# Two max-score pairs ahead of the third key score in each step of an attention loop

## The chip, the cores and the metric

The kernel runs on one core of a Trainium2 chip. The engines that matter here are TensorE (PE in the profile; PEld is its weight load), VectorE (DVE), ScalarE (ACT), GpSimd (POOL) and the DMA queue of SyncE (SP). Each engine works through its own instructions in the order in which they were written and meets the others through semaphores. The metric is the time of one execution on the device in microseconds (us). A run gives several such times and one profiled execution.

## The reference

A block of 4 sequences of 512 tokens with 256 channels: layer norm, causal self-attention and cross-attention with 16 heads of 16 channels, whose outputs are added, an output projection with a tanh gate, a second layer norm, and a mixture of experts (one shared expert, 8 routed ones, two per token). What matters here is the attention:

```
att = einsum('bhqd,bhkd->bhqk', q, k) * scale          # causal, 512 x 512 per head
y   = einsum('bhqk,bhkd->bhqd', softmax(where(causal, att, -inf)), v)
attc = einsum('bhqd,bhkd->bhqk', qc, kc) * scale       # cross: all 512 x 512
y   = y + einsum('bhqk,bhkd->bhqd', softmax(attc), vc)
y   = y.transpose(0, 2, 1, 3).reshape(B, T, C) @ Wp + bp
```

The two softmaxes subtract the largest score of each query, so the scores are computed twice: once with queries in rows to find the maxima, and once with keys in rows for the exponentials.

## The kernel before

The program has three stages: projections (to about 127 us), attention (127 to about 505 us) and the experts (to the end). The attention runs over 4 batches of 4 groups of 4 heads, 16 groups in all. The first and the last batch are written out; the two between are a loop that runs twice. A group has 8 steps, numbered v = 0 to 7. Steps 0 to 3 are the four key tiles of 128 keys of the cross-attention, steps 4 to 7 those of the causal attention. A key tile of the causal attention meets only the queries from it on, so its rows are 512, 384, 256 and 128 columns long.

In one step PE does the following (names as they are used below):

- four **key scores** K1 to K4, one for each head of the group (`key_scores`, L1167 to L1177): keys in rows, up to 512 queries in columns, into a PSUM bank each. Two banks take turns (`b_bank`), so a key score waits until the exponential of the key score two before it is done (`exp_done`). In groups 2 and 3 of the last batch four banks take turns.
- two **max scores** M1 and M2 (`score_unit`, L1152 to L1165), for the group that comes two groups later: two heads each, queries in rows, 512 keys or, in steps 4 to 7, 128 to 512 keys with a causal mask added by a second matmul (L1164). Each has two banks of its own. It waits until DVE has taken the maximum of the same kind of max score of the step before (`a_maxed`). In the last two groups there are none.
- the **value products** V of the step two before (`times_values`, L1179 to L1191): four heads side by side in one bank, in float32.
- in some steps one more piece behind K4: the row maxima into rows (step 1), the sums of the values into rows (L1204, steps 2 and 6), and in the batches after the first the work on the batch before: its columns (L1212 in group 0 and L1230 in group 2, steps 3 and 4), its output projection (L1220, group 0, steps 5 and 7) and its router (L1237, group 2, step 5).

ACT does the four exponentials of a step in order (L541), a copy of the finished sums of the values before the fourth of steps 1 and 5 (L552), and behind the fourth what closes the step: the first half of the row maxima in step 1 (L518), the copy of the columns in steps 3 and 4 of groups 0 and 2 (L557), one DMA issue (L567). DVE takes the maximum of M1 and then of M2 (L713), and after them what the step has besides: the normalising of the sums in steps 2 and 6 (L729, L732), the residual behind the output projection, the second layer norm. POOL sets the diagonal of causal probabilities to zero (L1020).

The order on each engine is the order in which these functions are called in `attention_batch`, of which each engine has its own.

Of the kernel before, what the change touches and what calls it, by code (L numbers as in the profile page):

```python
# [38 lines left out]
G = 4  # L39
# [27 lines left out]
def build(nc, x, ctx_in, w_proj, w_cross, w_out, part_bias, row_params, Wg, Ws1, Ws3, Ws2, We1, We3, We2, out):  # L67
    with ExitStack() as ctx:
# [244 lines left out]
        def key_tile(v):  # L313

            y, j = (1, v) if v < QT else (0, v - QT)
            return y, j, (0 if y else P * j)

        def b_bank(b, g, h):

            if isinstance(b, int) and b == BATCH - 1 and g >= 2:  # L320
                return (B_BANK + h if h < 2 else A_BANK + h - 2), 4
            return B_BANK + h % 2, 2

        def a_unit(k):

            y, r = (1, k) if k < 8 else (0, k - 8)
            qt, pair = r // 2, r % 2
            return y, qt, pair, (SEQ if y else P * (qt + 1))
# [756 lines left out]
        def _(pe):  # L1085
# [68 lines left out]
            def score_unit(u, b, g, k):  # L1154

                y, qt, pair, keys = a_unit(k)
                pe.wait_ge(a_maxed, AMAX0 + 16 * u + k - 1)
                slot = A_BANK + 2 * (k % 2)
                for s in range(2):
                    h = 2 * pair + s  # L1160
                    mm = pe.matmul(ps[:, slot + s, 0:keys], stk[0:ROWS, g, 2 * y, h, P * qt:P * qt + P],  # L1161
                                   stk[0:ROWS, g, 2 * y + 1, h, 0:keys], start=True, stop=bool(y))
                    if not y:
                        mm = pe.matmul(ps[:, slot + s, keys - P:keys], ident_b[:], causal_b[:], start=False, stop=True)  # L1164
                mm.then_inc(a_scores, 1)  # L1165

            def key_scores(b, g, v, h):  # L1167

                y, j, q0 = key_tile(v)
                bank, ring = b_bank(b, g, h)  # L1170
                if (g, v) == (2, 0):
                    ring = 2
                    if bank == A_BANK:
                        pe.wait_ge(a_maxed, AMAX0 + 16 * G * BATCH)
                pe.wait_ge(exp_done, EXP0 + 4 * (8 * (G * b + g) + v) + h + 1 - ring)
                pe.matmul(ps[:, bank, q0:SEQ], stk[0:STACKED, g, 2 * y + 1, h, P * j:P * j + P],  # L1176
                          stk[0:STACKED, g, 2 * y, h, q0:SEQ], start=True, stop=True).then_inc(b_scores, 1)  # L1177
# [63 lines left out]
            def attention_batch(b, first, last):  # L1241
                for g in range(G):
                    ahead_g, ahead_b = (g + 2) % G, b + (g + 2) // G
                    pe.wait_ge(stack_in[g], STACK_DMAS * (b + 1))
                    pe.wait_ge(max_in[g], 32 * (b + 1))
                    if not (last and g >= 2):
                        pe.wait_ge(stack_in[ahead_g], STACK_DMAS * (ahead_b + 1))
                    for v in range(8):

                        key_scores(b, g, v, 0)  # L1250
                        if not (last and g >= 2):
                            score_unit(G * b + g + 2, ahead_b, ahead_g, 2 * v)
                        key_scores(b, g, v, 1)

                        if v >= 2:
                            times_values(b, g, v - 2)
                        elif g > 0:
                            times_values(b, g - 1, 6 + v)
                        elif not first:
                            times_values(b - 1, G - 1, 6 + v)  # L1260
                        key_scores(b, g, v, 2)
                        if not (last and g >= 2):
                            score_unit(G * b + g + 2, ahead_b, ahead_g, 2 * v + 1)
                        key_scores(b, g, v, 3)
                        if v == 1 and not (last and g == G - 1):
                            max_to_rows(G * b + g + 1, (g + 1) % 2, job(b, "max", g))
                        if v == 2 and g > 0:
                            o_to_rows(G * b + g - 1, 0, job(b, "y", g - 1, 0))
                        elif v == 2 and not first:
                            o_to_rows(G * b - 1, 0, job(b, "prev", "y"))  # L1270
                        if v == 6:
                            o_to_rows(G * b + g, 1, job(b, "y", g, 1))
                        if not first and g == 0:
                            if v in (3, 4):
                                y_to_columns(b, v - 3)
                            if v in (5, 7):
                                project_out(b, (v - 5) // 2)
                        if not first and g == 2:
                            if v in (3, 4):
                                normed_to_columns(b, v - 3)  # L1280
                            if v == 5:
                                router(b)
# [158 lines left out]
```

## Time and profile before

| | |
|---|---|
| time, median of 3 runs | 856.09 us (855.72, 856.09, 863.31) |
| the profiled execution: its own time | 854.23 us |
| its span, first to last instruction | 852.2 us |
| mean granted clock of TensorE | 0.983 of 2.4 GHz |
| one group of the attention without work for other batches | 23.07 us |
| busy in the span: PE, DVE, ACT, POOL | 93%, 52%, 48%, 28% |

The time of an execution lies 2.0 us above its span. A share of busy time is a mean over three unlike stages. The records of PE carry modelled ends: a matmul of 512 columns reads 0.38 us, but the next one starts 0.22 us after it, so the distance between starts is what PE spends. In the timeline a row "x2" is two instructions merged, its second number the time that they cover together.

### The profile page before, as it was taken

The page shows a single profiled execution, that of the slowest core. Times are in us where ns is not written, and L with a number is a line of the kernel's source. Part 1 is how long each engine was busy: PE and PEld are TensorE (multiplying, and loading weights), DVE is VectorE, ACT ScalarE, POOL GpSimd, SP SyncE. Part 2 cuts the span into 40 slices and gives each one's busy share as a digit, 9 for nine tenths or more (in the row PEclk, how much of TensorE's full clock was granted, in tenths as well). Part 3 has the DMA queues.
Part 4 walks back from the last instruction along what each step waited for, and adds up shares of the span by engine and source line. Part 5 has one row for each costly group of instructions (what it writes and reads, how often), then busy time and mean ns, then how long its engine had stood idle before and what let it go on. Part 6 is the DMA issues. An engine that isn't in the chain of part 4 may idle for free. (4 is left out here: it accounts for less than half of the span.)

```text
span 852.2 us, 13620 instructions
## 1 busy us (share of the span) xinstructions
PE 790.0 (93%) x4108; PEld 407.0 (48%) x4109; DVE 443.1 (52%) x653; ACT 408.6 (48%) x847; POOL 235.3 (28%) x269
## 2 busy tenths in 40 slices
PE   1988979999999999999999989999899999999993
PEld 0544442333343433434353336656566666665662
DVE  4567876777768776887767113553222222222220
ACT  1342426777767666667767862222233333333331
POOL 5563441211113120221212220056222222222222
PEclk9998998999999998999999999999999999999998
DMA  8277376332323434223340105885223233222221
GB/s 239 96 188 215 121 187 164 96 86 71 83 53 94 121 96 101 60 71 89 89 101 3 58 1 173 283 277 190 89 35 48 44 43 47 46 43 45 48 43 18
DMA packets 62448, 84.23 MB, mean 99 GB/s; under 512 B 8512, under 2 KB 49216, under 8 KB 62400
## 3 DMA queue, kind: packets, MB, share of 16 engines
q1 hardware_dynamic: 51712, 70.23, 29.7%
q0 software_dynamic: 7152, 9.34, 6.8%
q10 hardware_dynamic: 3536, 4.08, 1.6%
q8 instruction: 23, 0.38, 0.2%
q14 instruction: 25, 0.20, 0.1%
HBM read 51.96 MB, written 31.66 MB: 98 GB/s over the span
## 5 line engine op out<-in xcount | busy, mean ns | idle before, releaser
L713 DVE TENSOR_REDUCE maxes<-ps 128x2 f32<-128x1024 f32 (+3 forms) x256 | 255.4, 1022 | 93.1 <-PE ps L1164 60.7
L541 ACT ACTIVATE arena<-ps 128x512 f32<-128x512 f32 (+3 forms) x512 | 252.0, 520 | 107.8 <-PE ps L1176 92.6
L1317 PE MATMUL ps<-arena 128*128 (+1 forms) x440 | 206.8, 593 | 0.0
L1176 PE MATMUL ps<-arena 98*128 98x512 bf16 (+3 forms) x512 | 171.2, 350 | 14.1 <-ACT arena L541 6.9
L1161 PE MATMUL ps<-arena 96*128 96x512 bf16 (+3 forms) x512 | 142.7, 349 | 3.5 <-DVE maxes L713 2.3
L1176 PEld LDWEIGHTS ps<-arena 98*128 98x128 bf16 x512 | 48.5, 98 | 158.5 <-ACT arena L541 131.5
L873 DVE SCALAR_TENSOR_TENSOR arena<-arena,ps 128x512 f32<-128x512 f32 x55 | 37.8, 687 | 161.2 <-ACT arena L606 161.2
L1190 PE MATMUL ps<-arena 128*32 128x512 f32 (+3 forms) x1024 | 116.1, 525 | 2.6 <-issue 1.2
L1070 POOL DMA_INDIRECT out<-arena x39 | 60.6, 1553 | 179.8 <-ACT arena L617 176.8
L1317 PEld LDWEIGHTS ps<-arena 128*128 128x128 f32 x440 | 78.4, 190 | 57.0 <-issue 54.1
L1331 PE MATMUL ps<-arena 128*128 (+1 forms) x440 | 104.2, 380 | 0.8 <-ACT arena L611 0.8
L1020 POOL TENSOR_SCALAR_AFFINE_SELECT arena<-arena 128x512 f32<-128x512 f32 x64 | 40.6, 635 | 161.3 <-ACT arena L541 161.3
L1331 PEld LDWEIGHTS ps<-arena 128*128 128x128 f32 x440 | 79.5, 190 | 10.1 <-issue 1.5
L606 ACT ACTIVATE arena<-ps 128x512 f32<-128x512 f32 x55 | 32.8, 597 | 98.2 <-PE ps L1317 94.3
L1161 PEld LDWEIGHTS ps<-arena 96*128 96x128 bf16 x512 | 49.6, 100 | 38.7 <-DVE maxes L713 12.3
L877 DVE TENSOR_TENSOR arena<-arena,ps 128x512 f32<-128x512 f32 x55 | 37.8, 688 | 44.4 <-PE ps L1317 44.2
L601 ACT COPY arena<-ps 128x256 f32<-128x256 f32 x55 | 20.5, 373 | 74.6 <-PE ps L1306 74.6
L1136 PE MATMUL ps<-arena 128*128 128x512 f32 x96 | 47.7, 629 | 4.9 <-DMA arena<-stacks 3.6
L507 ACT ACTIVATE arena<-ps,bias 128x512 bf16<-128x512 f32 x32 | 22.0, 688 | 63.2 <-PE ps L1136 61.3
L1164 PE MATMUL ps<-causal_b,ident_b 128*128 128x128 bf16 x256 | 51.2, 220 | 0.0
L978 POOL TENSOR_TENSOR arena<-arena 128x256 f32<-128x256 f32 x16 | 11.6, 727 | 140.2 <-DVE arena L732 140.2
L963 POOL TENSOR_TENSOR arena<-arena 128x512 bf16<-128x512 f32 x32 | 37.0, 1157 | 38.8 <-ACT arena L489 33.1
(132 smaller groups left out, 641.1 us busy)
## 6 DMA issues: line engine op xcount, KB each, us to landing
stacks<-arena SPq DMA_DIRECT2D x32, 384.0 KB, 2.6
arena<-stacks SPq DMA_DIRECT2D x64, 192.0 KB, 3.5
arena<-in_We SPq DMA_DIRECT2D x24, 512.0 KB, 5.6
arena<-stacks SPq DMA_DIRECT2D x64, 128.0 KB, 3.5
arena<-routed_rows SPq DMA_DIRECT2D x39, 129.0 KB, 2.1
arena<-stacks SPq DMA_DIRECT2D x64, 64.0 KB, 3.7
routed_rows<-pad SPq DMA_DIRECT2D x9, 387.0 KB, 4.6
xall<-in_x SPq DMA_DIRECT2D x4, 512.0 KB, 9.0
```

Of the source, the lines that this page charges most:

```text
L541: act.activation(prob[:, v % 4, h, q0:SEQ], ps[:, b_bank(b, g, h)[0], q0:SEQ], ACT.Exp, scale=SCALE).then_inc(exp_done, 1)
L713: dve.tensor_reduce(maxes[:, r, y, 2 * pair:2 * pair + 2, qt], ps[:, slot:slot + 2, 0:keys], AX, ALU.max).then_inc(a_maxed, 1)
L873: dve.scalar_tensor_tensor(out=gated[:, r % 2], in0=th[:, r % 2], scalar=1.0, in1=a, op0=ALU.add, op1=ALU.mult).then_inc(gated_ready, 1)
L1020: pool.affine_select(out=diag, in_=diag, compare_op=ALU.is_ge, fill=0.0, base=0, pattern=[[0, G], [1, P]], channel_multiplier=-1).then_inc ...
L1070: pool.indirect_dma_start(out=out[:, :], out_offset=bass.IndirectOffsetOnAxis(ap=xrow[:, r, DM:DM + 1].bitcast(mybir.dt.uint32), axis=0), ...
L1136: mm = pe.matmul(bank, wproj[:, t, k, P * half:P * half + P], xnT[:, k], start=k == 0, stop=k == KT - 1)
L1161: mm = pe.matmul(ps[:, slot + s, 0:keys], stk[0:ROWS, g, 2 * y, h, P * qt:P * qt + P], stk[0:ROWS, g, 2 * y + 1, h, 0:keys], start=True, s ...
L1164: mm = pe.matmul(ps[:, slot + s, keys - P:keys], ident_b[:], causal_b[:], start=False, stop=True)
L1176: pe.matmul(ps[:, bank, q0:SEQ], stk[0:STACKED, g, 2 * y + 1, h, P * j:P * j + P], stk[0:STACKED, g, 2 * y, h, q0:SEQ], start=True, stop=T ...
L1190: mm = pe.matmul(ps[32 * h:32 * h + 32, O_BANK, q0:SEQ], vaug[:, g % 2, v, h], prob[:, v % 4, h, q0:SEQ], start=j == 0, stop=j == QT - 1)
L1317: mm = pe.matmul(ps[:, 1 + 2 * m + r % 2], xT[:, r % 2, k], w13[:, e, m, k], start=k == 0, stop=k == KT - 1)
L1331: mm = pe.matmul(ps[:, DOWN_BANK, 0:DM], hT[:, r % 2, f], w2[:, e, f], start=f == 0, stop=f == FT - 1)
```

## The change

Within a step of the attention PE gets the second max scores M2 ahead of the third key score K3, and the value products V behind K3. The step K1 M1 K2 V K3 M2 K4 becomes K1 M1 K2 M2 K3 V K4. Nothing is added or removed. The instructions of ACT, DVE, POOL and SP and their order are the same as before, and so is PE's order outside the steps.

```diff
                         if not (last and g >= 2):
                             score_unit(G * b + g + 2, ahead_b, ahead_g, 2 * v)
                         key_scores(b, g, v, 1)
+                        if not (last and g >= 2):
+                            score_unit(G * b + g + 2, ahead_b, ahead_g, 2 * v + 1)
+                        key_scores(b, g, v, 2)
 
                         if v >= 2:
                             times_values(b, g, v - 2)
                         elif g > 0:
                             times_values(b, g - 1, 6 + v)
                         elif not first:
                             times_values(b - 1, G - 1, 6 + v)
-                        key_scores(b, g, v, 2)
-                        if not (last and g >= 2):
-                            score_unit(G * b + g + 2, ahead_b, ahead_g, 2 * v + 1)
                         key_scores(b, g, v, 3)
```

The order on PE, from K3 of step 2 to K3 of step 3 in a group of the first batch. L1176 is a key score, L1161 a max score, L1190 the value products (first row with its wait, then the other three), L1204 the sums into rows. Before:

```order
L1176 MATMUL ps<-arena 128x512 [waits exp_done]
L1161 MATMUL ps<-arena 128x512 [waits a_maxed]
L1161 MATMUL ps<-arena 128x512
L1176 MATMUL ps<-arena 128x512 [waits exp_done]
L1204 MATMUL ps<-ident,arena2 128x128 [waits misc_free,o_copied]
L1204 MATMUL ps<-ident,arena2 128x128 x3
L1176 MATMUL ps<-arena 128x512 [waits exp_done]
L1161 MATMUL ps<-arena 128x512 [waits a_maxed]
L1161 MATMUL ps<-arena 128x512
L1176 MATMUL ps<-arena 128x512 [waits exp_done]
L1190 MATMUL ps<-arena,arena2 32x512 [waits exp_done]
L1190 MATMUL ps<-arena,arena2 32x512 x3
```

And now, from K4 of step 2 to the value products of step 3:

```order
L1176 MATMUL ps<-arena 128x512 [waits exp_done]
L1204 MATMUL ps<-ident,arena2 128x128 [waits misc_free,o_copied]
L1204 MATMUL ps<-ident,arena2 128x128 x3
L1176 MATMUL ps<-arena 128x512 [waits exp_done]
L1161 MATMUL ps<-arena 128x512 [waits a_maxed]
L1161 MATMUL ps<-arena 128x512
L1176 MATMUL ps<-arena 128x512 [waits exp_done]
L1161 MATMUL ps<-arena 128x512 [waits a_maxed]
L1161 MATMUL ps<-arena 128x512
L1176 MATMUL ps<-arena 128x512 [waits exp_done]
L1190 MATMUL ps<-arena,arena2 32x512 [waits exp_done]
L1190 MATMUL ps<-arena,arena2 32x512 x3
```

Between two value products stand four key scores and two max scores in both, but the four are K3, K4, K1, K2 before and K4, K1, K2, K3 now, and the max scores of one step now follow each other with one key score between them.

The second place is step 3 to 4 of group 0 of the last batch, where L1212 turns the columns of the batch before. Before, from K4 of step 3:

```order
L1176 MATMUL ps<-arena 128x512 [waits exp_done]
L1212 MATMUL ps<-ident,arena2 128x128 [waits misc_free,y_added]
L1212 MATMUL ps<-ident,arena2 128x128 x3
L1176 MATMUL ps<-arena 128x512 [waits exp_done]
L1161 MATMUL ps<-arena 128x128 [waits a_maxed]
L1164 MATMUL ps<-causal_b,ident_b 128x128
L1161 MATMUL ps<-arena 128x128
L1164 MATMUL ps<-causal_b,ident_b 128x128
L1176 MATMUL ps<-arena 128x512 [waits exp_done]
L1190 MATMUL ps<-arena,arena2 32x512 [waits exp_done]
```

And now, from the K1 behind the columns:

```order
L1176 MATMUL ps<-arena 128x512 [waits exp_done]
L1161 MATMUL ps<-arena 128x128 [waits a_maxed]
L1164 MATMUL ps<-causal_b,ident_b 128x128
L1161 MATMUL ps<-arena 128x128
L1164 MATMUL ps<-causal_b,ident_b 128x128
L1176 MATMUL ps<-arena 128x512 [waits exp_done]
L1161 MATMUL ps<-arena 128x128 [waits a_maxed]
L1164 MATMUL ps<-causal_b,ident_b 128x128
L1161 MATMUL ps<-arena 128x128
L1164 MATMUL ps<-causal_b,ident_b 128x128
L1176 MATMUL ps<-arena 128x512 [waits exp_done]
L1190 MATMUL ps<-arena,arena2 32x512 [waits exp_done]
```

The last key score ahead of the value products is K2 before and K3 now. K2 waits for the exponential of K4 of the step before, K3 for that of K1 of its own step.

## Rows read from the trace of the kernel before

**Rows 1.** The page, busy time, share of the span and instructions by engine.

```profile
PE 790.0 (93%) x4108; PEld 407.0 (48%) x4109; DVE 443.1 (52%) x653; ACT 408.6 (48%) x847; POOL 235.3 (28%) x269
```

**Rows 2.** Windows (groups 2, 4, 8): length; busy PE, PEld, DVE, ACT, POOL; clock; DMA.

```profile
175.60:198.67 23.07, 22.30 (x157) 8.38 (x154) 17.48 (x22) 16.71 (x35) 3.82 (x6) 1.00 0.36 88
221.72:247.80 26.08, 25.82 (x181) 12.55 (x178) 19.64 (x24) 17.80 (x38) 4.45 (x7) 1.00 0.34 84
318.27:348.86 30.59, 28.70 (x181) 13.34 (x178) 19.80 (x24) 17.95 (x38) 4.45 (x7) 0.89 0.29 71
```

**Rows 3.** Timeline of PE, group 2, steps 2 to 4: start, us covered, instruction.

```profile
181.82 0.39 PE L1176 MATMUL ps<-arena 98*128 98x512 bf16 x1 [0.15 <-ACT arena L541]
...
186.42 0.39 PE L1176 MATMUL ps<-arena 98*128 98x512 bf16 x1
...
187.08 0.81 PE L1176 MATMUL ps<-arena 98*128 98x512 bf16 x2
...
188.15 0.39 PE L1176 MATMUL ps<-arena 98*128 98x512 bf16 x1
188.47 1.07 PE L1190 MATMUL ps<-arena 128*32 128x512 f32 x8
189.46 0.39 PE L1176 MATMUL ps<-arena 98*128 98x512 bf16 x1
```

**Rows 4.** Timeline of ACT in the same group, steps 1 to 5.

```profile
181.15 0.61 ACT L541 ACTIVATE arena<-ps 128x512 f32<-128x512 f32 x1
181.64 0.26 ACT L518 ACTIVATE mrow<-ps 32x128 bf16<-32x128 f32 x1
...
186.84 2.33 ACT L541 ACTIVATE arena<-ps 128x512 f32<-128x512 f32 x4 [0.72 <-PE ps L1176]
...
192.68 0.49 ACT L541 ACTIVATE arena<-ps 128x384 f32<-128x384 f32 x1 [0.77 <-PE ps L1176]
```

**Rows 5.** Timeline of PE in group 2: step 0, and steps 5 and 6.

```profile
176.78 0.64 PE L1190 MATMUL ps<-arena 128*32 128x256 f32 x8
177.35 0.39 PE L1176 MATMUL ps<-arena 98*128 98x512 bf16 x1
...
195.31 0.28 PE L1176 MATMUL ps<-arena 98*128 98x256 bf16 x1
...
195.88 0.27 PE L1176 MATMUL ps<-arena 98*128 98x256 bf16 x1
195.99 0.60 PE L1204 MATMUL ps<-ident,arena 128*128 128x128 f32 x4
```

**Rows 6.** Timeline of DVE behind step 6 of group 2.

```profile
196.96 0.25 DVE L729 RECIPROCAL arena<-ps 128x16 f32<-128x16 f32 x1
...
197.81 3.49 DVE L713 TENSOR_REDUCE maxes<-ps 128x2 f32<-128x1024 f32 x3 [0.15 <-DVE arena L732]
```

**Rows 7.** Timeline of PE in group 4, K3 of steps 3, 4 and 5.

```profile
232.55 0.39 PE L1176 MATMUL ps<-arena 98*128 98x512 bf16 x1
...
235.63 0.39 PE L1176 MATMUL ps<-arena 98*128 98x512 bf16 x1
...
238.51 0.34 PE L1176 MATMUL ps<-arena 98*128 98x384 bf16 x1
```

**Rows 8.** Timeline of ACT, step 3 to 4, in group 4.

```profile
234.12 0.58 ACT L557 COPY arena<-ps 128x512 f32<-128x512 f32 x1
234.59 1.11 ACT L541 ACTIVATE arena<-ps 128x512 f32<-128x512 f32 x2
```

**Rows 9.** The same place in group 6, ACTq being ACT's DMA issue.

```profile
283.19 0.58 ACT L557 COPY arena<-ps 128x512 f32<-128x512 f32 x1
283.28 0.44 ACTq L567 DMA_DIRECT2D shared_rows<-arena  x1
283.93 1.08 ACT L541 ACTIVATE arena<-ps 128x512 f32<-128x512 f32 x2 [0.16 <-PE ps L1176]
```

**Rows 10.** Timeline of ACT where the loop over batches turns (group 8).

```profile
321.28 1.08 ACT L541 ACTIVATE arena<-ps 128x512 f32<-128x512 f32 x2 [2.54 <-issue]
```

## The prediction

> **What bounds the kernel now.** I read the page first [rows 1]. PE is busy for 93% of the span, every other engine for about half or less, so PE's distance from start to start is the time, and its waits are what an order can change. The change touches the attention alone, so I read that by groups [rows 2]: 23.07 us for a group without work for another batch, at a granted clock of 1.00 (2.4 GHz). DVE is busy for 17.5 us of it and ACT for 16.7, so neither is the bound as a sum. Then I read the timeline of PE and of ACT for one step [rows 3, 4]. The reader is to see that ACT stands idle for 0.72 us in every full step, until a key score that is queued behind the value products, and that PE nevertheless does not run through: it waits for ACT too.
>
> The two waits belong to one cycle. Between two value products PE has four key scores; call them a, b, c, d. There are two banks, so c waits for the exponential of a, and d for that of b. The pieces are:
>
> - key score to the start of its exponential: 186.42 to 186.84, 0.42 [rows 3, 4]
> - one exponential of 512 columns 0.61, two in a row 0.49 from start to start (181.15 to 181.64) [rows 4]
> - end of an exponential to the key score that waited for it: 181.76 to 181.82, 0.06 [rows 3, 4]
> - so a to c is at least 0.42 + 0.60 + 0.06 = 1.08. In [rows 3] c would be due at 186.42 + 1.08 = 187.50, and the pair of key scores from 187.08 covers 0.81, its second thus starting at about 187.50
> - PE itself: a key score 0.22 to the next start, so a full pair of max scores 0.44 (186.42 to 187.08 is 0.66 for both), key score to value products 0.32, value products to the next key score 1.00 (188.47 to 189.46) [rows 3]
>
> **The change part by part.** PE's instructions are the same in number, so no busy time is removed or added, and on ACT, DVE, POOL and SP nothing is reordered. What changes is which key score is a, b, c and d. Before, the burst is K3 M2 K4 / K1 M1 K2, with the slash where the step ends and its closing jobs stand. Now it is K4 / K1 M1 K2 M2 K3.
>
> *Full steps.* Before: a, M2, b, then c, waiting until 1.08, then M1 (0.22 + 0.44) and d at 1.74, value products at 2.06, the next a at 3.06. Measured is 3.04 (186.42 to 189.46) [rows 3], where M1 is a small one and d waits for the exponential of b instead. After: a, b at 0.22, M1, and PE is ready for c at 0.88, but the exponential of a holds c until 1.08 as before; M2, d at 1.74; b's exponential ended at 0.42 + 0.49 + 0.60 = 1.51, so d does not wait; value products at 2.06, next a at 3.06. The stall of 0.20 has moved from K1 to K2, and ACT's 0.72 idle stays, because c and d are still the last two key scores that ACT gets before the value products. The term is 0.
>
> *From step 3 to 4.* Before, a full M2 of step 3 stood between a and b. Now both pairs in the burst are small ones of step 4, and d waits for b's exponential: 1.51 + 0.06 = 1.57, value products 1.89, next a 2.89 against 3.04. That is -0.15 for each ordinary group.
>
> *Step 6 to step 0 of the next group.* Here DVE decides. K4 of step 6, its turning of the sums ends 0.71 later (195.88 to 196.59) [rows 5]. DVE's normalising takes 0.85 from its start to the next maximum (196.96 to 197.81) [rows 6]. Before, it started late behind M2's maximum; now that is done earlier, and it starts about 0.04 after the turning. So the maximum of M1 of step 7 starts at 0.71 + 0.04 + 0.85 = 1.60. Three maxima in a row cover 3.49, the last 1.23, so 1.13 each [rows 6]: that of M2 of step 7 ends at 1.60 + 1.13 + 1.23 = 3.96. M2 of step 0 waits for it, until 4.02. Behind it: one pair 0.44, K3, to the value products 0.32, and value products of 256 columns 0.57 (176.78 to 177.35) [rows 5], 1.33 in all: K4 at 5.35. Before, the same work, from K3 of step 6 to K3 of step 0, took 177.35 + 23.07 - 195.31 = 5.11; so PE by itself is ready for M2 by 5.11 - 1.33 = 3.78, and DVE does hold it. That is +0.24. The other five transitions come out the same in both orders to 0.1 by the same walk, and I take 0. Sum for an ordinary group: +0.09. There are nine (0 to 3, 5, 7, 9, 11, 13): **+0.8**.
>
> *Jobs that close a step on ACT.* This is the term that I had to look for. Before, d was K2, which waits for the exponential of K4. Now d is K3, which waits for that of K1, and ACT does K1's exponential only behind the closing job. In steps 3 and 4 of groups 4, 6, 8, 10 and 12 that job is the copy of the columns [rows 8], which delays the exponential by 0.47 from its own start. After, for step 3 to 4: a at 0, its exponential at 0.42, the copy at 0.42 + 0.49 = 0.91, K1's exponential at 1.38, done at 1.98, d at 2.04, value products 2.36, next a at 3.36. Before: 235.63 - 232.55 = 3.08 [rows 7], all of it PE's own work. +0.28. In groups 6 and 10 a DMA issue behind the copy (L567) makes the 0.47 into 0.74 (283.19 to 283.93) [rows 9]: +0.55. For step 4 to 5, with exponentials of 384 columns (0.49) [rows 4]: d at 1.38 + 0.49 + 0.06 = 1.93, next a at 1.93 + 0.32 + 1.00 = 3.25, against 238.51 - 235.63 = 2.88 [rows 7]: +0.37. Groups 4, 8 and 12: 0.65 each, without the +0.24, since their projection in step 7 leaves DVE time. Groups 6 and 10: 0.55 + 0.37 + 0.24 = 1.16 each. Together 2.0 + 2.3 = **+4.3**. The row maxima that close step 1 (L518, 0.16 more ahead of the next exponential) [rows 4] still fit, since K4's exponential is late there for both orders: 0. No row shows this wait in the new place; its lower bound is 0 (ACT ready in time), its upper one the whole 0.58 of the copy per step, 10 x 0.58 = 5.8. I take the walk, which uses rows of the very places.
>
> *The rest.* The last two groups have four banks and no max scores: 0. At the loop's turn ACT is away for 2.54 [rows 10] and PE waits for it in either order: 0, within 0.3.
>
> **Sum**: 0.8 + 4.3 = 5.1. The profiled execution becomes 854.2 + 5.1 = 859.3. The median of the runs is 1.9 above that execution, so the prediction for a median is 856.1 + 5.1 = **861.2 us**, 0.6% longer.
>
> **The rivals.**
>
> *The stall goes* (faster). The value products now have an exponential more behind K3 to cover them; if ACT's stock lasted, the 0.20 that PE loses in a full step would vanish: five steps with 512 columns, 14 groups: 14 us, 842. Half of it gives 849. For it: ACT's 0.72 idle per step is real. Against: c waits 1.08 after a in both orders, and PE has only 0.88 to do between. Chance 0.10, of which 0.07 below 847.5.
>
> *The two max scores get in DVE's way* (slower). M1 and M2 of a step now start 0.88 apart instead of half a step, and M2 stands ahead of K3. DVE needs 1.13 for each, 2.26 of a step's 3.06. It decides as soon as another DVE job takes more than the 0.80 left; normalising (0.85, twice in a group) and the row maxima of step 1 are near it. My sum has one such wait in a group; if each of the three costs 0.3, 14 groups lose 12.6, against the 11 x 0.24 = 2.6 in the sum: 871. Chance 0.13.
>
> *The clock falls* (slower). The granted clock is 1.00 in all groups with their short waits, and 0.89 only in group 8, where ACT's turn leaves PE idle [rows 2, 10]; that group took 30.59 against 26.08 of group 4, with the same work. A fall thus costs some 2.0 to 2.5 besides the wait itself. If the longer waits of steps 3 and 4 brought one in each of five groups, with 2.2 each: 861 + 11 = 872. The Trainium skill, "TensorE: Matmul & The Clock Gate", section "A second HAM failure mode: psum-queue depth-cycling", describes just this: brief idling between groups of matmuls that cycle through PSUM banks makes the clock swing. The trace of before does not agree so far, with its 1.00 through groups that wait in each step. Chance 0.02.
>
> The change does reorder what it says, as PE's order shows; that it moves nothing in time (856) lies within the forecast's range.
>
> **How the numbers follow.** Forecast 0.75, from 854 (no ACT and no DVE term, and 14 x 0.15 gained from step 3 to 4) to 866 (the ACT term at 5.8 and the DVE wait in two places of a group, 14 x 0.24 more than in the sum). About 1% is what a measurement of this kernel can tell from no change: 847.5 to 864.7. Of the forecast I put 0.06 above that. Faster 0.07; slower 0.13 + 0.02 + 0.06 = 0.21; within 0.72. For 8 in 10 I take 850 to 867: the forecast, the weak half of the first rival and the weakest part of the second.
>
> **What would show it.** Right: an ordinary group at 23.1 still; ACT idle 0.7 in a full step, now ahead of K4's exponential; PE's stall ahead of K2 instead of K1; step 3 to 4 with the copy of columns at 3.36 and, in groups 6 and 10, 3.63; M2 of step 0 waiting for DVE at 0.3 to 0.4. Wrong: a group clearly under 22.8 (the stall went), waits for DVE in steps 1 to 4 (the second rival), a clock under 1.00 in other groups than the eighth.

## The result and the profile after

| | before | after |
|---|---|---|
| median of 20 runs each | 856.27 us (852.63 to 863.78) | 863.73 us (860.53 to 869.09) |
| ratio after to before, 95% interval | | 1.0075 [1.0053, 1.0097] |
| the profiled execution: its own time, its span | 854.23, 852.2 us | 862.18, 860.2 us |
| mean granted clock | 0.983 | 0.982 |
| the attention, first K1 to last K4 | 375.37 us | 382.67 us |

The change costs 0.75%. Forecast were 861.2 us and 0.6%, with 850 to 867 as the range.

Of the 8.0 us between the two spans 7.3 lie in the attention. The remaining 0.7 lies in stages that the change does not touch (1.9 less ahead of the attention, 2.6 more behind it), so single executions differ by more than that there. From the start of one group to the start of the next (us):

| groups | before | after | difference | predicted |
|---|---|---|---|---|
| 0 | 25.23 | 28.00 | +2.77 | +0.09 |
| 1 to 3 | 69.20 | 69.37 | +0.17 | +0.27 |
| 4 and 5 | 48.97 | 50.00 | +1.03 | +0.74 |
| 6 | 24.37 | 25.68 | +1.31 | +1.16 |
| 7 and 8 (the loop turns between them) | 53.79 | 54.77 | +0.98 | +0.74 |
| 9 | 22.90 | 22.75 | -0.15 | +0.09 |
| 10 and 11 | 47.57 | 48.88 | +1.31 | +1.25 |
| 12 and 13 | 48.99 | 49.73 | +0.74 | +0.74 |
| 14 and 15 | 34.36 | 33.50 | -0.86 | 0 |

So groups 1 to 13 give +5.4 where 5.0 was forecast. The first group and the last two, +2.8 and -0.9, had no term.

The windows of groups 0, 2, 4 and 6, with the columns of [rows 2]:

```profile
125.37:153.37 28.00, 26.45 (x133) 8.73 (x134) 15.83 (x18) 16.02 (x33) 4.29 (x7) 0.76 0.48 131
176.60:199.67 23.07, 21.94 (x155) 8.38 (x155) 17.43 (x23) 16.75 (x35) 3.81 (x6) 1.00 0.35 88
222.74:249.99 27.25, 26.13 (x179) 12.62 (x180) 19.06 (x24) 18.11 (x38) 4.45 (x7) 1.00 0.30 80
272.73:298.41 25.68, 24.61 (x180) 11.20 (x179) 18.32 (x26) 17.96 (x38) 5.03 (x8) 1.00 0.37 100
```

The ordinary group 2 takes 23.07 us, as in [rows 2], though every burst in it was rearranged. Groups 4 and 6 are longer at the same clock, so their loss is one of waits. Group 0 is the only one of the four with a clock under 1.00; it had 0.86 before.

**A step inside a group.** From step 0 to 1 both pairs of max scores are full ones and PE has no other piece to do, so this step is the walk's full step, with shorter value products. PE in group 2 before, K4 and K1 together:

```profile
178.02 0.81 PE L1176 MATMUL ps<-arena 98*128 98x512 bf16 x2
```

The pair covers 0.81, so K1 starts at 178.44, where PE could have started it at 178.24. After:

```profile
179.18 0.60 PE L1176 MATMUL ps<-arena 98*128 98x512 bf16 x2
179.62 0.60 PE L1161 MATMUL ps<-arena 96*128 96x512 bf16 x2
180.26 0.39 PE L1176 MATMUL ps<-arena 98*128 98x512 bf16 x1
```

K4 and K1 now follow each other at once, and K2 starts at 180.26, where PE could have started it at 180.06 (179.62 and a pair of 0.44). The stall of 0.20 has moved from K1 to K2, and the step takes 2.41 in both.

The timeline of PE from K3 of step 3 to K1 of step 5, answering to [rows 3], where the pairs of step 4 are small:

```profile
186.91 0.38 PE L1176 MATMUL ps<-arena 98*128 98x512 bf16 x1
...
188.22 0.61 PE L1176 MATMUL ps<-arena 98*128 98x512 bf16 x2
...
189.29 0.39 PE L1176 MATMUL ps<-arena 98*128 98x512 bf16 x1 [0.24 <-ACT arena L541]
...
189.78 0.39 PE L1176 MATMUL ps<-arena 98*128 98x512 bf16 x1
190.10 1.06 PE L1190 MATMUL ps<-arena 128*32 128x512 f32 x8
191.10 0.55 PE L1176 MATMUL ps<-arena 98*128 98x512 bf16 x2
```

K4 and K1 go together behind V (188.22 x2). The wait of 0.24 stands ahead of K2 (189.29), and K3 does not wait. From K4 to K4 it is 191.10 - 188.22 = 2.88; 2.89 was worked out for step 3 to 4. ACT in the same stretch keeps its idle time, which is now ahead of the exponential of K4, as against [rows 4]:

```profile
188.64 2.16 ACT L541 ACTIVATE arena<-ps 128x512 f32<-128x512 f32 x4 [0.72 <-PE ps L1176]
```

**The closing copy.** PE in group 4, from K4 of step 3 to K4 of step 4, answering to [rows 7]:

```profile
234.61 0.39 PE L1176 MATMUL ps<-arena 98*128 98x512 bf16 x1
234.84 0.60 PE L1212 MATMUL ps<-ident,arena 128*128 128x128 f32 x4
235.28 0.38 PE L1176 MATMUL ps<-arena 98*128 98x512 bf16 x1
...
236.67 0.39 PE L1176 MATMUL ps<-arena 98*128 98x512 bf16 x1 [0.32 <-ACT arena L541]
236.99 1.06 PE L1190 MATMUL ps<-arena 128*32 128x512 f32 x8
237.99 0.39 PE L1176 MATMUL ps<-arena 98*128 98x512 bf16 x1
```

And ACT there, answering to [rows 8]:

```profile
235.04 0.60 ACT L541 ACTIVATE arena<-ps 128x512 f32<-128x512 f32 x1 [0.72 <-PE ps L1176]
235.53 0.58 ACT L557 COPY arena<-ps 128x512 f32<-128x512 f32 x1
236.00 1.69 ACT L541 ACTIVATE arena<-ps 128x512 f32<-128x512 f32 x3
```

The copy goes in between the exponentials of K4 and K1. That of K1 therefore starts at 236.00 and ends at 236.60, K3 starts at 236.67, and V is late. The step takes 3.38 (237.99 - 234.61); 3.36 was worked out.

**From step 6 to the next group.** PE, then DVE, in group 2, answering to [rows 5, 6]:

```profile
196.88 0.28 PE L1176 MATMUL ps<-arena 98*128 98x256 bf16 x1
197.00 0.60 PE L1204 MATMUL ps<-ident,arena 128*128 128x128 f32 x4
...
200.93 0.60 PE L1161 MATMUL ps<-arena 96*128 96x512 bf16 x2 [0.23 <-DVE maxes L713]
...
202.25 0.60 PE L1176 MATMUL ps<-arena 98*128 98x512 bf16 x2
```

```profile
198.51 4.62 DVE L713 TENSOR_REDUCE maxes<-ps 128x2 f32<-128x1024 f32 x4 [0.15 <-DVE arena L732]
```

K4 to K4 is 202.25 - 196.88 = 5.37. M2 of step 0 starts at 200.93, 4.05 behind K4, where 4.02 was worked out, and it waits for DVE.

### The profile page after: what moved, and what is told of

Read it like the earlier page. It is cut to its first block and busy times, and to the rows that moved or that the text cites. A ratio compares the mean times of both kernels' runs of the same rounds, so it can differ in the third digit from the quotient of the medians.

```text
span 860.2 us, 13620 instructions
## 1 busy us (share of the span) xinstructions
PE 792.1 (92%) x4108; PEld 407.6 (47%) x4109; DVE 441.6 (51%) x653; ACT 410.2 (48%) x847; POOL 235.3 (27%) x269
## 5 line engine op out<-in xcount | busy, mean ns | idle before, releaser
L713 DVE TENSOR_REDUCE maxes<-ps 128x2 f32<-128x1024 f32 (+3 forms) x256 | 252.2, 1022 | 77.9 <-PE ps L1164 51.2
L1176 PE MATMUL ps<-arena 98*128 98x512 bf16 (+3 forms) x512 | 166.3, 352 | 18.5 <-ACT arena L541 13.2
L1161 PE MATMUL ps<-arena 96*128 96x512 bf16 (+3 forms) x512 | 142.2, 349 | 5.6 <-DVE maxes L713 5.5
L1176 PEld LDWEIGHTS ps<-arena 98*128 98x128 bf16 x512 | 46.3, 98 | 160.3 <-ACT arena L541 131.7
L1190 PE MATMUL ps<-arena 128*32 128x512 f32 (+3 forms) x1024 | 117.2, 530 | 1.1 <-POOL arena L1020 0.7
L1317 PEld LDWEIGHTS ps<-arena 128*128 128x128 f32 x440 | 78.4, 190 | 57.0 <-issue 54.1
L1161 PEld LDWEIGHTS ps<-arena 96*128 96x128 bf16 x512 | 48.9, 99 | 46.3 <-DVE maxes L713 16.9
```

The costliest lines, as they stand in the source:

```text
L713: dve.tensor_reduce(maxes[:, r, y, 2 * pair:2 * pair + 2, qt], ps[:, slot:slot + 2, 0:keys], AX, ALU.max).then_inc(a_maxed, 1)
L1190: mm = pe.matmul(ps[32 * h:32 * h + 32, O_BANK, q0:SEQ], vaug[:, g % 2, v, h], prob[:, v % 4, h, q0:SEQ], start=j == 0, stop=j == QT - 1)
L1317: mm = pe.matmul(ps[:, 1 + 2 * m + r % 2], xT[:, r % 2, k], w13[:, e, m, k], start=k == 0, stop=k == KT - 1)
```

## Experiments

The theory: only what stands between a key score and the key score two later counts. In a full step the stall moves and keeps its size. The order pays where a job on ACT or DVE comes ahead of the release that the last key score of a burst waits for. The rivals: DVE is the cause as such, since M1 and M2 are close together; the clock; or a loss outside the groups. The diffs are cut short and stand against the changed kernel, that of the kernel before with its loop written out against the kernel before. Each run has one profile, so the time of a group is that of one execution; a ratio is that of many executions to those of the kernel before, taken beside them.

**The change once more**, unedited, with the experiments that follow.

> The changed kernel once more. Theory (the stall only moves; ACT's closing jobs and one DVE wait make up the loss): 1.005 to 1.009 of the time before. In the profile an ordinary group at 23.07, step 3 to 4 with the copy of columns at 3.37 and 3.62, step 7 to 0 at 2.65, as in its first profile. Group 0 is the open point: it took 28.0 there against 25.2 before, at half clock for 13.7 us against 6.8. If that comes with the change, it is at 28 again; if it is chance, nearer to 25.

Measured: 862.81 us, 1.0082 [1.0055, 1.0109]. Group 0 took 28.05, and the other groups repeat those of the first profile. The half clock in group 0 was no accident of one execution.

**The closing copy behind the first exponential of the next step.**

```diff
+                    if h == 0 and after_first:
+                        after_first()      # columns_out and store_rows of the step before
...
-                        if not first and v in (3, 4) and g in (0, 2):
-                            columns_out(b, ("yt" if g == 0 else "rt") + str(v - 3))
...
-                        if not first and (g, v) == (2, 3):
-                            store_rows(b)
```

> The changed order on PE, but ACT does the copy of the columns (and the DMA issue behind it) after the first exponential of the next step instead of ahead of it. Theory of the closing jobs: K3 no longer waits for it, step 3 to 4 goes from 3.37 and 3.62 to about 2.9, step 4 to 5 from 3.21 to about 2.88, 4.3 us less in all than the changed kernel: a ratio of 1.001 to 1.004 to the time before. Rival (the two max scores in DVE's way, or the clock in the first group, make the loss): no difference from the changed kernel, 1.007.

Measured: 860.28 us, 1.0061 [1.0031, 1.0091]. Step 3 to 4 takes 3.05 (3.37 and 3.62 in the change), step 4 to 5 takes 2.93 (3.21). The windows of groups 4 and 6:

```profile
224.66:251.31 26.65, 25.96 (x179) 12.64 (x179) 19.07 (x24) 18.11 (x38) 4.45 (x7) 1.00 0.33 82
274.06:298.89 24.83, 24.32 (x179) 11.20 (x179) 18.32 (x26) 17.87 (x38) 5.02 (x8) 1.00 0.40 104
```

They gave back 0.60 and 0.85. The ratio is above the 1.001 to 1.004 that was expected, and its interval does not part it from the changed kernel's; the steps do. They show the term on ACT's closing jobs: with PE's order the same and the copy one exponential later, the two steps together are back at 5.98, against 3.08 + 2.88 = 5.96 in the kernel before. ACT at this place:

```profile
236.97 1.25 ACT L541 ACTIVATE arena<-ps 128x512 f32<-128x512 f32 x2 [0.72 <-PE ps L1180]
238.12 0.58 ACT L559 COPY arena<-ps 128x512 f32<-128x512 f32 x1
238.58 1.11 ACT L541 ACTIVATE arena<-ps 128x512 f32<-128x512 f32 x2
```

The exponentials of K4 and K1 are now one piece ("x2"), and the copy delays that of K2, for which nothing ahead of V waits.

**The turning of the sums of step 6 ahead of K3**, so that DVE can normalise earlier.

```diff
                             score_unit(G * b + g + 2, ahead_b, ahead_g, 2 * v + 1)
+                        if v == 6:
+                            o_to_rows(G * b + g, 1, job(b, "y", g, 1))
                         key_scores(b, g, v, 2)
...
-                        if v == 6:
-                            o_to_rows(G * b + g, 1, job(b, "y", g, 1))
```

> The changed order, with the turning of the causal-free sums of step 6 moved from behind K4 to ahead of K3 of the same step, so that DVE normalises under the value products. Theory of the DVE wait: M2 of step 0 no longer waits, step 7 to 0 goes from 2.65 to about 2.3, 11 groups, 2 to 4 us less than the changed kernel: 1.003 to 1.005 of the time before. If step 7 to 0 stays at 2.65, something else than the normalising holds it.

Measured: 861.93 us, 1.0064 [1.0034, 1.0093]. An ordinary group takes 22.81 instead of 23.07, the step into the next group 2.35 instead of 2.65. PE there, M1, K2 and M2 of step 0, without the wait for DVE:

```profile
201.89 0.60 PE L1161 MATMUL ps<-arena 96*128 96x512 bf16 x2
...
202.64 0.61 PE L1161 MATMUL ps<-arena 96*128 96x512 bf16 x2
```

So DVE's term of +0.24 is shown as well. The total missed the 1.003 to 1.005 that was expected: in the profiled execution group 14 took 19.93 instead of 18.24, at a clock of 0.92, and the two groups around the loop's turn 56.3 instead of 54.8.

**Both of these edits together.** The diff is the sum of the two.

> The changed order with both moves of the earlier runs, the later copy and the earlier turning. If the closing jobs (4.3) and the DVE wait (2 to 4) are the whole loss and add up: 6 to 8 us below the changed kernel, 0.996 to 1.001 of the time before, with an ordinary group at 22.7 to 22.8. If they overlap or something else is the loss, it stays above 1.003.

Measured: 856.96 us, 1.0034 [1.0010, 1.0059]. Ordinary groups take 22.81, groups 4 and 6 take 26.52 and 24.50. That is above the 0.996 to 1.001 for the case that the two jobs are the whole loss: with both repairs the new order still does not beat the old one. Of the 3.2 us by which the attention is longer than before, group 0 (28.15) has 2.9 and the two groups around the loop's turn 1.3; the other groups together are 1.0 shorter than before. The two repairs with the old start and the loop written out were not run together.

**Each half of the change by itself.** First M2 alone ahead of K3, with V where it was (K1 M1 K2 M2 V K3 K4):

```diff
                             score_unit(G * b + g + 2, ahead_b, ahead_g, 2 * v + 1)
-                        key_scores(b, g, v, 2)
-
...
                             times_values(b - 1, G - 1, 6 + v)
+                        key_scores(b, g, v, 2)
                         key_scores(b, g, v, 3)
```

> Half of the change: M2 goes ahead of K3, but the value products stay there as well: K1 M1 K2 M2 V K3 K4. By the cycle of four key scores (a K3, b K4, c K1, d K2): c still waits until 1.08, d at 1.74, then M2 0.44 stands between d and the value products and the next a comes at 3.5 instead of 3.06; in steps 4 to 7 0.2 to 0.5 more. About +2.7 per group, 885 to 900 us. A theory in which M2's place does not matter and only the key score ahead of the value products counts expects about 856.

Then V alone behind K3 (K1 M1 K2 K3 V M2 K4):

```diff
-                        if not (last and g >= 2):
-                            score_unit(G * b + g + 2, ahead_b, ahead_g, 2 * v + 1)
                         key_scores(b, g, v, 2)
...
                             times_values(b - 1, G - 1, 6 + v)
+                        if not (last and g >= 2):
+                            score_unit(G * b + g + 2, ahead_b, ahead_g, 2 * v + 1)
                         key_scores(b, g, v, 3)
```

> The other half of the change: the value products go behind K3, M2 stays behind them: K1 M1 K2 K3 V M2 K4. By the cycle of four key scores (a K4, b K1, c K2, d K3): c at 1.08, d at 1.57, value products until 2.89, and M2 then stands outside the burst: the next a at 3.33 in a full step against 3.06, 0.2 more in steps 4 to 6. About +1.8 per group plus the 4 us of ACT's closing jobs: 880 to 890 us. A theory in which one more exponential ready under the value products is what helps expects 845 to 856.

Measured: 889.53 us, 1.0394 [1.0315, 1.0473], and 873.28 us, 1.0211 [1.0157, 1.0265]. The ordinary group 2 of each, and what PE waited for in that of M2 alone (us in total, times, longest):

```profile
184.49:209.89 25.40, 22.46 (x153) 8.03 (x154) 17.34 (x22) 16.27 (x36) 3.83 (x6) 1.00 0.32 79
```

```profile
174.90:198.84 23.94, 22.81 (x156) 8.68 (x154) 17.39 (x22) 16.30 (x35) 3.82 (x6) 1.00 0.34 84
```

```profile
PE ps L1176 <- ACT arena L541: 2.8, 7, 0.5
```

The halves cost 2.3 and 0.9 us for a group; together they cost nothing. By the walk: with M2 alone the burst is K3 K4 / K1 M1 K2 M2, so M2 stands behind the last key score, where it covers no wait for ACT and only delays V; nothing stands between K3, K4 and K1. With V alone it is M2 K4 / K1 M1 K2 K3, and M2 stands ahead of the first. Only the two moves together keep both pairs between the first and the last key score. The rival that DVE is to blame gains nothing here: M1 and M2 are as far apart with M2 alone as in the change, farther with V alone, and in neither group 2 does a max score on PE wait for DVE. The size for V alone was half of what the walk had given, and its total below the 880 to 890 that was expected.

**V behind K1 and the two pairs behind K3** (K1 V K2 K3 M1 M2 K4), where by the walk a full step has no stall.

```diff
                         key_scores(b, g, v, 0)
-                        if not (last and g >= 2):
-                            score_unit(G * b + g + 2, ahead_b, ahead_g, 2 * v)
-                        key_scores(b, g, v, 1)
...
+                        key_scores(b, g, v, 1)
+                        key_scores(b, g, v, 2)
+                        if not (last and g >= 2):
+                            score_unit(G * b + g + 2, ahead_b, ahead_g, 2 * v)
+                        if not (last and g >= 2):
+                            score_unit(G * b + g + 2, ahead_b, ahead_g, 2 * v + 1)
                         key_scores(b, g, v, 3)
```

> A new order from the same cycle: K1 V K2 K3 M1 M2 K4. What must lie between each key score and the one two later is 1.08, and the work between them is one V (1.3) and two M (0.44 each); with V between K1 and K2 and both M between K3 and K4 each such pair has at least 1.3 of PE's own work in a full step, so no key score should wait: 2.85 a full step instead of 3.06, steps 4 to 6 at 2.5 to 2.6 instead of 2.85 to 3.05 (only step 1, where V is short, 0.26 longer). An ordinary group 21.7 instead of 23.07, about 19 us in all: 832 to 845 us. The closing copies cost nothing, since K3 comes after V. Rival: M1 and M2 side by side run into DVE's two maxima (2.3 us), which then set the step: no gain, 855 to 865.

Measured: 858.14 us, 1.0003 [0.9973, 1.0033], a miss. The waits went as the walk had it. The windows of groups 2 and 8, then all that PE waited for in groups 1 to 3 together:

```profile
176.05:198.44 22.39, 21.82 (x156) 8.62 (x154) 17.01 (x22) 16.13 (x35) 3.81 (x6) 1.00 0.34 90
321.25:352.55 31.30, 30.00 (x177) 13.50 (x178) 17.46 (x22) 17.34 (x37) 3.82 (x6) 0.83 0.30 70
```

```profile
PE ps L1190 <- ACT arena L552: 0.6, 3, 0.2
```

PE waits for another engine for 0.2 us in each of these groups, so hardly more than the 0.7 us gained was to be had from waits, and 21.7 was out of reach. In the profiled execution the gain is spent elsewhere: group 0 takes 26.84 against 25.23, group 14 takes 19.01 against 18.35, and groups 7 and 8 take 58.8 against 53.8, group 8 at a clock of 0.83. That execution (861.38) is 3.2 us longer than the median, so how much of this stands in the median is not shown. At the turn PE itself stops, between K4 of step 7 and K1 of group 8, and waits for nothing that the profile shows:

```profile
316.36 0.22 PE L1176 MATMUL ps<-arena 98*128 98x128 bf16 x1
321.25 0.60 PE L1176 MATMUL ps<-arena 98*128 98x512 bf16 x1 [4.67 <-issue]
```

**The old order in steps 0 and 1 of the very first group only.**

```diff
-                        if not (last and g >= 2):
+                        if first and g == 0 and v < 2:
+                            key_scores(b, g, v, 2)
                             score_unit(G * b + g + 2, ahead_b, ahead_g, 2 * v + 1)
-                        key_scores(b, g, v, 2)
+                        else:
+                            if not (last and g >= 2):
+                                score_unit(G * b + g + 2, ahead_b, ahead_g, 2 * v + 1)
+                            key_scores(b, g, v, 2)
```

> The changed order everywhere but in steps 0 and 1 of the very first group, which keep the order of before, with no value products there. If the slower start of the attention (28.0 against 25.2 us in group 0, longer at half clock) comes from K3 standing behind M2 while ACT is not yet ready, it goes back to about 25 and the ratio from 1.007 to 1.004. If it is chance, group 0 and the ratio are as in the changed kernel.

Measured: 861.22 us, 1.0058 [1.0030, 1.0087]. Group 0 of it:

```profile
127.90:152.92 25.02, 23.09 (x133) 8.17 (x134) 15.63 (x18) 15.79 (x33) 4.06 (x7) 0.86 0.54 144
```

25.02 at a clock of 0.86, where the change has 28.00 at 0.76. So the first group's 2.8 us come from the order of two steps. The other profiles agree: in the seven profiles with the order of the change in these steps group 0 has a clock of 0.76 or 0.77, and in the six with the order of before 0.86 or 0.87 (0.81 with the two pairs behind K3). The total does not show it: its interval takes in the expected 1.004 and the change's 1.0075. In the profiled execution (864.28, 3.1 above the median) groups 7 and 8 took 59.3, against 54.8 in the change: PE stopped at the turn for 3.0 us ("issue"), as in the kernel above.

**The loop over batches written out**, in the kernel before and in the change, on all four engines, with each order as it was.

```diff
-            with pe.Fori(1, BATCH - 1) as b:
+            for b in range(1, BATCH - 1):
                 attention_batch(b, False, False)
```

> The kernel before with the loop over the two middle batches written out on ACT, DVE, POOL and PE, nothing else. The loop's turn costs 53.8 us for groups 7 and 8 in the first profile against 49.4 for groups 11 and 12, the same work at the written-out end of the loop. If that is the turn itself (an engine that waits for nothing but its own instructions, and the clock that falls behind it), 4.4 us go: 0.994 to 0.996 of the time before. If a written-out program must wait for its instructions as well, nothing goes.

> The changed kernel with the loop written out: the change measured without the turn, which is 3 to 10 us by chance of the program. Theory (closing jobs 4.3, DVE wait less the gain of step 3 to 4 about 0.8, slower start of group 0 2.8): 7 to 8 us above the written-out kernel before, 1.003 to 1.005 of the time before. If the turn were the cause of the loss, it would stand beside the written-out kernel before.

Measured: 850.59 us, 0.9956 [0.9934, 0.9978], and 856.47 us, 1.0021 [1.0001, 1.0040], both against the kernel before (854.46 in this set). Group 8 of the one and of the other:

```profile
315.25:341.31 26.06, 25.82 (x181) 12.41 (x179) 19.63 (x24) 17.80 (x38) 4.45 (x7) 1.00 0.34 83
```

```profile
322.41:349.39 26.98, 26.13 (x179) 12.37 (x180) 19.10 (x24) 18.00 (x38) 4.46 (x7) 1.00 0.34 80
```

The turn costs the kernel before some 4 us: group 8 falls from 30.59 [rows 2] to 26.06, its clock stays at 1.00, and the median gains 3.9. Between the two written out kernels the change costs 5.9 us in the median and 6.4 in the attention: group 0 +2.8, groups 4, 8 and 12 +0.92 each, 5, 9 and 13 -0.18 each, 6 and 10 +1.07 each, group 1 +0.15, the last two -0.86. That is less than the 7 to 8 us and 1.003 to 1.005 that were expected, but it does not go with the turn. So the change's cost does not come from the turn. Two details of the looped form go: step 3 to 4 of groups 6 and 10 takes 3.37 instead of 3.62, so that ACT's DMA issue (L567) no longer delays anything (it starts 0.05 us ahead of the copy there, 0.09 behind the copy's start in the loop), and step 1 to 2 of group 4, 3.61 in the looped change, is 3.35 again.

**That order in part**: the loop written out, K1 V K2 K3 M1 M2 K4 from step 2 on, and the order of the kernel before in steps 0 and 1 and in the last two groups.

```diff
+                        old = v < 2 or (last and g >= 2)
...
+                        if old:
+                            pair(0)
+                            key_scores(b, g, v, 1)
+                            values()
+                            key_scores(b, g, v, 2)
+                            pair(1)
+                        else:
+                            values()
+                            key_scores(b, g, v, 1)
+                            key_scores(b, g, v, 2)
+                            pair(0)
+                            pair(1)
```

> Written out; steps 0 and 1 and the last two groups in the order of before, steps 2 to 7 in the order K1 V K2 K3 M1 M2 K4. With that order everywhere, an ordinary group took 22.39 against 23.07, step 0 to 1 lost 0.24 (V is short there), group 0 lost 1.6 and group 14 0.7, and the loop's turn took 5 more. With the old order in those places and no turn: 0.7 + 0.2 per group, 14 groups, about 10 us below the written-out kernel before, 0.982 to 0.988 of the time before. If the two max scores side by side meet DVE's other jobs, less: 0.990.

Measured: 850.18 us, 0.9934 [0.9911, 0.9957], a miss, and no different from the kernel before written out. Groups 1 to 3 gain 0.2 each (22.86), groups 5, 9 and 13 gain 0.65 (22.20), and group 0 gains 0.6 (24.64). Groups 4 and 6 lose 0.65 and 0.45 (26.71 and 24.73). The attention as a whole takes 369.93 us against 370.21. What PE waits for from 130 to 490 us:

```profile
PE ps L1161 <- DVE maxes L713: 4.9, 10, 0.5
PE ps L1176 <- ACT arena L541: 2.0, 2, 1.9
PE ps L1190 <- ACT arena L552: 1.7, 9, 0.2
```

The waits for ACT in full steps are nearly gone; ten waits of 0.5 for DVE have come in their place, at M1 of step 0, where the two orders meet.

**The same with the later closing copy.** The diff of the later closing copy on top of the last.

> The same, with ACT's copy of the columns after the first exponential of the next step. In the new order K3 stands behind V, and the copy should hardly be felt; step 3 to 4 with the copy was 3.05 to 3.29 there, where PE's own work is about 3.05. At most 1 us below the kernel with the copy in its place; if K3 waits for it after all, 2 to 3 us.

Measured: 849.59 us, 0.9943 [0.9917, 0.9969]. Groups 4 and 6 take 26.72 and 24.73, as without it. In this order no key score ahead of V waits for the exponential behind the copy, and the copy's place costs nothing. It confirms the reading of the closing jobs from the other side: the copy itself is not what costs.

The three fastest kernels (849.6 to 850.6, intervals overlapping) have the loop written out in common, and no order among them is faster clear of the noise.

## Why the prediction was right, and where it was not

**Right: the stall moves.** From step 0 to 1 the stall of 0.20 stands ahead of K2 instead of K1, and the step kept its 2.41. The ordinary group is 23.07 in both. The first rival (the stall goes) would have needed 22.8 or less. The prediction spoke of every full step, though, and that is too much: from step 2 to 3 (3.28 in both) PE waits nowhere, since the turning of the sums (L1204) fills the time, and from step 1 to 2 it stalls ahead of K2 in both orders, behind ACT's copy (L552). ACT's idle time is 0.72 only behind value products of 512 columns, and 0.29 from step 0 to 1, where they are short. So the 14 us of the first rival were priced too high.

**Right: the closing jobs.** 3.37, 3.62 and 3.21 for the steps behind a copy, where 3.36, 3.63 and 3.25 were worked out. Moving the copy by one exponential takes the loss away, which shows the cause. The 3.62 is bound to the looped form. Groups 6 and 10 lose 0.15 more from step 2 to 3 (3.46 against 3.31), for which there was no term.

**Right: DVE at the end of a group.** +0.26 (5.37 against 5.11) where +0.24 was forecast, and it goes when the normalising can start earlier. Step 3 to 4 gave -0.17 against -0.15. The other transitions, taken as nothing, gave -0.08 in all, so that an ordinary group comes out at 0.0 instead of +0.09. The second rival (DVE in the way all over) would show waits for DVE in steps 1 to 4; in group 2 of the change PE waits for DVE once, for 0.23, ahead of M2 of step 0. The sum had this wait at 0.24; the 0.3 to 0.4 named as the sign was too long.

**Wrong: the first group counted as an ordinary one.** The prediction gave it +0.09, and it took +2.77. The clock is part of it. The prediction said that only group 8 was under 1.00; group 0 had 0.86 before, which a look at its window would have shown, and has 0.76 now. Its steps 0 and 1 are not like others: there are no value products yet. The timeline of PE, change first, then before:

```profile
128.53 1.10 PE L1176 MATMUL ps<-arena 98*128 98x512 bf16 x2 [0.59 <-ACT arena L541]
129.83 0.61 PE L1176 MATMUL ps<-arena 98*128 98x512 bf16 x1 [0.20 <-ACT arena L541]
130.23 1.06 PE L1161 MATMUL ps<-arena 96*128 96x512 bf16 x2
...
136.78 1.94 PE L1190 MATMUL ps<-arena 128*32 128x512 f32 x8
...
139.35 0.60 PE L1161 MATMUL ps<-arena 96*128 96x512 bf16 x2
```

```profile
130.49 0.61 PE L1176 MATMUL ps<-arena 98*128 98x512 bf16 x1 [1.47 <-ACT arena L541]
130.89 1.06 PE L1161 MATMUL ps<-arena 96*128 96x512 bf16 x2
...
134.30 0.60 PE L1161 MATMUL ps<-arena 96*128 96x512 bf16 x2
```

The granted clock is 0.51 from the first key score to the pair that reads 0.60 (127.30 to 134.30 before, 125.37 to 139.30 now) and 1.00 behind it, so a pair of max scores that reads 1.06 runs at 1.2 GHz and one that reads 0.60 at 2.4. In both kernels PE comes to the attention out of 3.5 to 3.6 us of idle time and runs at the lower clock from the first max score on. Before, full clock is back at 134.3, after 6.8 us; with the change at 139.3, after 13.7 us. Ahead of that PE has short waits of 0.59 and 0.20 where it had one of 1.47 before, and otherwise works through. That the order of steps 0 and 1 decides it is shown (25.02 with the old order there); by what way it holds the lower clock longer is left open. The third rival had the clock as a cost, but in the groups with closing copies, of which 4 and 6 stayed at 1.00. The Trainium skill, "TensorE: Matmul & The Clock Gate", section "A second HAM failure mode: psum-queue depth-cycling", tells of a kernel in which frequent short idle times between groups of matmuls that cycle through PSUM banks make the clock swing. The steady groups here do not agree: PE waits in them again and again, 0.15 to 0.3 us at a time, and they keep 1.00.

**Missed, the other way: the last two groups.** They were taken as 0 and gave -0.86. They have four banks and no max scores, and their gain lies in step 1 to 2 of each (3.22 before, 2.74 and 2.80 after) and in step 5 to 6 of the last (2.34, 1.86), less 0.36 at the entry into group 14, where PE now waits 0.33 for DVE. No experiment took this apart, but the traces show where the time was: the value products of step 2 in both groups and of step 6 in the last start 0.1 or less after ACT's copy of the finished sums (L552) ends. PE stood idle ahead of them for 0.62, 0.62 and 0.63 before and for 0.13, 0.13 and 0.19 now, with K3 ahead of them.

**Missed: 0.26 at the loop's entry.** In step 1 of group 4 ACT's copy (L552) starts 0.26 later than in the other groups, in the looped change and its looped variants, and not where the loop is written out. The trace does not name its cause.

The median of the changed kernel lies 2.5 above the forecast. The missed terms come to 2.77 - 0.86 + 0.26 = 2.2. So the order's cost in the steady groups was foreseen by its mechanism, but over a third of the 7.3 us in the attention stands in a place that the prediction had counted as ordinary; that the median still came near the forecast is in part luck, as the missed terms stayed small and partly cancel.

## What to carry to other kernels

With a ring of two banks, walk from each producer to the one two later and write down only what stands between them on both engines; a move that leaves the same work between the two pays nothing. Then ask, of each release that is now waited for, what the releasing engine still has ahead of it: a short job that closed a step for free before can stand on the path after. Price the first pass and the last pass by themselves, since a rule for the steady step says nothing of them, and compare such orders with the loop written out, where its turn does not add a cost of its own to each.

## What was not expected of the hardware

- The start of the attention runs at 1.2 GHz for 6.8 us or for 13.7 us, depending on the order of two steps with the same instructions. It costs 2.8 us.
- A turn of the loop over batches costs some 4 us in the kernel before, and groups 7 and 8 take 53.8 us there, 54.1 to 59.3 in the change and in six other looped kernels (62.3 with M2 alone, whose other groups are longer too), and 49.1 and 50.0 when the loop of the two orders is written out. Which engine stops differs: ACT for 2.5 us in the kernel before and in the change, PE for 2.9 to 4.7 us in the seven other looped kernels, with the same number of instructions. What decides that was not settled.
- ACT's DMA issue behind the copy costs 0.25 us in the looped form (3.62) and nothing when the loop is written out (3.37).
